# Building the diagonal tables of B for the second scan direction by DMA, through an image in DRAM

### What does this kernel compute?

```python
def _selective_scan(u, dt, A, B, C, D):
    def step(h, inp):
        u_t, dt_t, B_t, C_t = inp
        dA = jnp.exp(dt_t[..., None] * A)
        h = h * dA + dt_t[..., None] * B_t[:, None, :] * u_t[..., None]
        y = jnp.einsum('bdn,bn->bd', h, C_t)
        return (h, y)
    _, ys = jax.lax.scan(step, h0, xs)
    return jnp.moveaxis(ys, 0, 2) + u * D[None, :, None]
```

### Which lines change?

The four spreads of direction 1 leave GpSimd. In their place an image of the tables, `d_img`, lies in DRAM. GpSimd clears a tile `blank` at the start; a DMA writes it over the whole image (four groups of 128 x 456 numbers) behind the broadcast loads of C of direction 0. When `bT` of direction 1 is there, two DMAs write its numbers onto the diagonals of the image, in cells of 8 numbers (2 samples x 4 states); then four DMAs load the image's groups into `D1`. For this, a position's 8 numbers lie side by side in `D1` (order position, sample, state), where they were in runs of 57 positions before (order sample, state, position); the matmuls of direction 1 so read their moving operand with a stride of 8 numbers. ScalarE writes `bT` in the order group, sample, state. The loads of C of direction 1 are put between the new DMAs. Direction 0 is unchanged.

```diff
--- before.py
+++ after.py
@@ -50,7 +50,6 @@
 PE_AT = {'var': 8, 'gate': (9, 11), 'x_proj': 5, 'dt_proj': 6, 'dt_last': 7, 'dtu': (10, 11, 12), 'skip': (15, 20)}
 ACT_AT = {'var': 9, 'gate': (11, 15), 'silu': 5, 'rows': 6, 'first': 7, 'exp': 8, 'log': 9, 'turned': (11, 13, 14), 'dx': (11, 15), 'woutc': 15}
 DVE_AT = {'s1': (15, 16), 's2': 17, 'dt': (19, 21, 23)}
-POOL_AT = (5, 6, 11, 15)
 SPREAD0 = (0, 2, 4)
 SOFT = ((0, 1), (1, DK))
 STEPS = len(SOFT)
@@ -66,7 +65,7 @@
 
 
 def fusion_block(nc, pat_in, wtok_in, c96_in, txt_in, win_in, c128_in, wdt_in, wout_in, wqk_in, wv_in, wp_in, wg2_in,
-                 qc_in, mask_in, back_in, out, c_rows):
+                 qc_in, mask_in, back_in, out, c_rows, d_img):
     ctx = ExitStack()
     with ctx:
         def sb(name, shape, dtype=F32):
@@ -107,6 +106,7 @@
         one = sb("one", [128, 1])
         warm = sb("warm", [128, 512], BF16)
         minus = sb("minus", [128, 128], BF16)
+        blank = sb("blank", [128, HALF * B * STATES])
         eye = sb("eye", [128, HALF])
         negA = sb("negA", [128, 2, DK, NS])
         D0 = sb("D0", [128, GROUPS * B * STATES * HALF])
@@ -196,13 +196,20 @@
 
             return k // 2 + 1 if k < TURNED else TURNED // 2 + k - TURNED + 1
 
+        def img_diagonal(h):
+
+            cell, row = B * STATES, HALF * B * STATES
+            return bass.AP(d_img.tensor, 64 * h * row, [[row + cell, HALF], [128 * row, GROUPS], [1, cell]])
+
         def lanes(x):
 
             return x.rearrange("p (h c) -> p h c", c=HALF)
 
         def diag_b(d):
 
-            return (D0, D1)[d][:].rearrange("p (q b n c) -> p q b n c", q=GROUPS, b=B, n=STATES)
+            if d:
+                return D1[:].rearrange("p (q c b n) -> p q b n c", q=GROUPS, b=B, n=STATES)
+            return D0[:].rearrange("p (q b n c) -> p q b n c", q=GROUPS, b=B, n=STATES)
 
         CEN, VAR, PROJ = (5, 4), 7, (6, 0, 1, 3)
         SCORES, VALUES, PROB_T, HEADS = (0, 1), (6, 2), (4, 3), (0, 1)
@@ -246,8 +253,8 @@
 
         names = ("val0 val1 head att01 att2 mask_bias rstdS masked sc1 lnA lnO conv00 conv01 ld_pat ld_wtok0 ld_wtok1 ld_96 "
                  "ld_txt ld_win ld_winz ld_128 ld_wdt ld_wout ld_tail const zero_col ones cen tap warm minus eye "
-                 "patch tok mean cenM cenA sqA varA varT lnT rstdT rstdA inp xinc conv conv2 diagc0 diagc1 cv1 xcs xp rows0 rows1 "
-                 "c_out c_in0 c_in1 c_in2 c_in3 negA0 negA bt bT0 bT1 D0 D1 turn dT0 dT1 dT2 dTd dx skip "
+                 "blank img cells d1_0 d1_1 d1_2 d1_3 patch tok mean cenM cenA sqA varA varT lnT rstdT rstdA inp xinc conv conv2 diagc0 diagc1 cv1 xcs xp rows0 rows1 "
+                 "c_out c_in0 c_in1 c_in2 c_in3 negA0 negA bt bT0 bT1 D0 turn dT0 dT1 dT2 dTd dx skip "
                  "attz dtp xabs xexp xlog w s1 s2 dtv dtuv bu bu_half dA hs hc hc_last ysum ysum_last yturn tail yg0 yg1 ygT back0 back1 zp zs "
                  "opc cenO sqO varO rstdO xnO qke g1e glp gm1 gm2 gex wmean woutc small vp q0 sc mx "
                  "pe_ pn ptp pte mix zc fin0 fin1 outd scaled proj").split()
@@ -273,15 +280,39 @@
                 sp.dma_start(dst[:], src).then_inc(s["ld_tail"], 16)
             sp.dma_start(wg2[HD:CM, :], wg2_in).then_inc(s["ld_tail"], 16)
 
-            for d in range(2):
+            def c_store(d):
                 sp.wait_ge(s["rows%d" % d], 1)
                 sp.dma_start(c_rows[d].rearrange("n (x c) -> n x c", c=HALF), rows[NS:2 * NS, d, :, 0:HALF])\
                   .then_inc(s["c_out"], 16)
+
+            def c_fetch(d, k):
+                n0, n1 = ((0, STATES), (STATES, NS))[k]
                 sp.wait_ge(s["c_out"], 16 * (d + 1))
-                for k, (n0, n1) in enumerate(((0, STATES), (STATES, NS))):
-                    sp.dma_start(cbc[:, d, n0:n1, :],
-                                 c_rows[d:d + 1, n0:n1, :].to_broadcast([128, n1 - n0, NT]))\
-                      .then_inc(s["c_in%d" % (2 * d + k)], 16)
+                sp.dma_start(cbc[:, d, n0:n1, :], c_rows[d:d + 1, n0:n1, :].to_broadcast([128, n1 - n0, NT]))\
+                  .then_inc(s["c_in%d" % (2 * d + k)], 16)
+
+            def img_fetch(q):
+                sp.wait_ge(s["cells"], 32)
+                sp.dma_start(D1[:, q * HALF * B * STATES:(q + 1) * HALF * B * STATES], d_img[q]).then_inc(s["d1_%d" % q], 16)
+
+            c_store(0)
+            c_fetch(0, 0)
+            c_fetch(0, 1)
+            sp.wait_ge(s["blank"], 1)
+            sp.dma_start(d_img.rearrange("q p n -> p q n"),
+                         blank[:].rearrange("p (o n) -> p o n", o=1).to_broadcast([128, GROUPS, HALF * B * STATES]))\
+              .then_inc(s["img"], 16)
+            c_store(1)
+            sp.wait_ge(s["img"], 16)
+            sp.wait_ge(s["bT1"], 1)
+            for h in range(2):
+                sp.dma_start(img_diagonal(h), bT[64 * h:64 * h + HALF, 1, :].rearrange("p (q x) -> p q x", q=GROUPS))\
+                  .then_inc(s["cells"], 16)
+            c_fetch(1, 0)
+            img_fetch(0)
+            c_fetch(1, 1)
+            for q in range(1, GROUPS):
+                img_fetch(q)
             sp.wait_ge(s["tail"], 1)
             sp.wait_ge(s["fin1"], CK)
             sp.dma_start(out[1, :, 0:ROW], fin[:, 1, :]).then_inc(s["outd"], 16)
@@ -308,6 +339,8 @@
             gp.memset(xnO[:], 1.0).then_inc(s["ones"], 1)
             gp.memset(g1[:], 1.0).then_inc(s["ones"], 1)
             gp.memset(fin[:, :, CK * T:ROW], 0.0).then_inc(s["tail"], 1)
+            gp.memset(blank[:], 0.0).then_inc(s["blank"], 1)
+            gp.wait_ge(s["blank"], 1)
             gp.wait_ge(s["ones"], 3)
             gp.wait_ge(s["tail"], 1)
             gp.memset(att[HD:128, :, 1, :], 0.0).then_inc(s["attz"], 1)
@@ -338,18 +371,18 @@
             gp.wait_ge(s["tap"], 2)
             y = bt(tap[:, 0, :])[:, :, 0:T - 1]
             gp.tensor_tensor(y, y, bt(tap[:, 1, :])[:, :, 1:T], ALU.add).then_inc(s["tap"], 1)
-            def spread(d, q):
-
-                b_cols = bT[:, d, :].rearrange("p (b n o) -> p b n o", b=B, o=1)
-                gp.tensor_tensor(diag_b(d)[:, q], eye[:].rearrange("p (x y c) -> p x y c", x=1, y=1)
+            def spread(q):
+
+                b_cols = bT[:, 0, :].rearrange("p (b n o) -> p b n o", b=B, o=1)
+                gp.tensor_tensor(diag_b(0)[:, q], eye[:].rearrange("p (x y c) -> p x y c", x=1, y=1)
                                  .to_broadcast([128, B, STATES, HALF]),
                                  b_cols[:, :, q * STATES:(q + 1) * STATES, :].to_broadcast([128, B, STATES, HALF]),
-                                 ALU.mult).then_inc(s["D%d" % d], 1)
+                                 ALU.mult).then_inc(s["D0"], 1)
 
             gp.wait_ge(s["eye"], 1)
             gp.wait_ge(s["bT0"], 1)
             gp.wait_ge(s["dtuv"], 1)
-            spread(0, 0)
+            spread(0)
 
             def weigh(k, n):
 
@@ -363,7 +396,7 @@
                 n = 2 if k < TURNED else 1
                 if k // 2 in SPREAD0 and k % 2 == 0:
                     gp.wait_ge(s["dtuv"], DK)
-                    spread(0, 1 + SPREAD0.index(k // 2))
+                    spread(1 + SPREAD0.index(k // 2))
                 d, q, _, _ = unit_of(k)
                 gp.wait_ge(c_load(d, q), 16)
                 gp.wait_ge(s["hs"], k + n)
@@ -375,9 +408,6 @@
                 if k >= 2 * NHB:
                     gp.wait_ge(s["ysum"], times(k - 2 * NHB))
                 weigh(k, n)
-                if k // 2 in POOL_AT:
-                    gp.wait_ge(s["bT1"], 1)
-                    spread(1, POOL_AT.index(k // 2))
 
             gp.wait_ge(s["ld_tail"], 112)
             gp.tensor_copy(maskb[:], mask[:]).then_inc(s["mask_bias"], 1)
@@ -490,7 +520,9 @@
                     ac.activation(rows[0:NX, 1, :, 0:HALF], lanes(bank(TURN, NX)), ACT.Copy).then_inc(s["rows1"], 1)
                 if m == ACT_AT["first"]:
                     ac.wait_ge(s["bt"], 2 * B)
-                    ac.activation(bT[:, 1, :], bank(TURN, 128, B * NS), ACT.Copy).then_inc(s["bT1"], 1)
+                    ac.activation(bT[:, 1, :].rearrange("p (q b n) -> p b q n", q=GROUPS, b=B),
+                                  bank(TURN, 128, B * NS).rearrange("p (b q n) -> p b q n", q=GROUPS, b=B), ACT.Copy)\
+                      .then_inc(s["bT1"], 1)
                     ac.wait_ge(s["dtp"], DK + 2)
                     ac.wait_ge(s["s2"], STEPS)
                     ac.activation(flat(spe[:, 0:2, :]), bank(PREP, 128, 2 * NT), ACT.Abs).then_inc(s["xabs"], 1)
@@ -948,7 +980,7 @@
                     if q == 0:
                         pe.wait_ge(s["dTd"], i + 1)
                     if i == 0:
-                        pe.wait_ge(s["D1"], q + 1)
+                        pe.wait_ge(s["d1_%d" % q], 16)
                 half_input(2 * m + 1, 1).then_inc(s["bu_half"], 1)
                 half_input(2 * m, 0).then_inc(s["bu_half"], 1)
 
@@ -1314,7 +1346,8 @@
             for k, v in per_core[0].items()]
```

(3 more changed lines are left out.)

### What does the profiler show before the change?

The page is one execution under the profiler, slowest core; times in us unless marked ns, Lnnn a source line. Parts: engine busy times, 40 slices in busy tenths (PEclk is TensorE's granted clock), DMA queues, the critical chain, the costliest instruction groups (busy, mean ns, idle before and its releaser), DMA issues.

```text
span 106.6 us, 2310 instructions; the slowest of 8 cores (104.7 to 106.6 us)
## 1 busy us (share of the span) xinstructions
PE 90.6 (85%) x854; PEld 63.3 (59%) x854; DVE 78.0 (73%) x133; ACT 73.7 (69%) x182; POOL 64.2 (60%) x62
## 2 busy tenths in 40 slices
PE   5996979988989799989899779767977899998840
PEld 1383962844456567666556647554854698676640
DVE  0003099799999786899999999989999732688420
ACT  4000768799999969999997999999920106928510
POOL 7500955130699999987666999999999400300000
PEclk9999999999999999999999999999999999999999
DMA  3989660108870000398000000000000000000010
GB/s 80 224 213 255 147 145 24 31 0 131 241 335 0 6 0 6 97 271 329 13 0 0 6 0 0 0 6 0 0 0 6 0 0 0 6 0 0 0 49 27
DMA packets 3420, 7.05 MB, mean 66 GB/s; under 512 B 1248, under 2 KB 2275, under 8 KB 3152
## 3 DMA queue, kind: packets, MB, share of 16 engines
q1 hardware_dynamic: 3296, 6.81, 23.2%
q10 hardware_dynamic: 112, 0.09, 0.3%
HBM read 6.68 MB, written 0.21 MB: 65 GB/s over the span
## 4 chain that ended last, share of the span: by engine, by line
PE 53%; DVE 19%; POOL 10%; DMA 9%; issue 4%; ACT 1%; DVEq 0%; POOLq 0%
PE ps L862 51%; POOL hc L359 10%; DVE hs L701 8%; DMA cbc<-c_rows 6%; DMA c_rows<-rows 3%; DVE xc L632 2%; DVE spr L725 1%; DVE prob L841 1%; PE ps L1120 1%; DVE wmean L637 1%; DVE xin L620 1%; DVE nmax L812 1%; DVE zT L749 1%; POOL warm L296 1%; PE ps L1137 0%
## 5 line engine op out<-in xcount | busy, mean ns | idle before, releaser
L701 DVE TENSOR_TENSOR_SCAN hs<-dA,ps 128x456 f32<-128x456 f32 x48 | 49.4, 1085 | 2.7 <-PE ps L862 2.2
L359 POOL TENSOR_TENSOR hc<-hs,cbc 128x912 f32<-128x912 f32 (+1 forms) x25 | 45.1, 1828 | 4.8 <-DVE dtu L736 2.7
L412 ACT ACTIVATE dA<-dt,negA 128x226 f32<-128x226 f32 x96 | 37.2, 473 | 0.6 <-DVE dt L732 0.6
L862 PE MATMUL ps<-D,early 57*128 57x228 f32 x192 | 30.3, 393 | 3.2 <-DVE hs L701 2.4
L862 PE MATMUL ps<-c,hc 64*114 64x64 f32 (+1 forms) x360 | 21.0, 226 | 4.0 <-POOL hc L359 3.5
L862 PEld LDWEIGHTS ps<-c,hc 64*114 64x114 f32 (+1 forms) x360 | 17.0, 132 | 11.8 <-POOL hc L359 8.1
L862 PEld LDWEIGHTS ps<-D,early 57*128 57x128 f32 x192 | 14.6, 186 | 7.8 <-DVE hs L701 4.4
L344 POOL TENSOR_TENSOR D<-eye,bT 128x456 f32<-128x456 f32 x8 | 7.6, 949 | 6.6 <-DVE dtu L683 6.6
L862 PE MATMUL ps<-warm 128*128 128x512 bf16 (+1 forms) x36 | 9.0, 381 | 1.3 <-POOL warm L296 1.3
L319 POOL TENSOR_TENSOR D<-c 128x512 f32<-128x512 f32 x3 | 3.1, 1038 | 6.3 <-DMA c<-in_c 6.3
L442 ACT ACTIVATE sq<-cenA 96x228 f32<-96x228 f32 x2 | 0.7, 385 | 8.4 <-DVE cenA L614 8.4
(11 more groups left out here) (170 smaller groups left out, 131.7 us busy)
## 6 DMA issues: line engine op xcount, KB each, us to landing
cbc<-c_rows SPq DMA_DIRECT2D x2, 1368.0 KB, 9.8
cbc<-c_rows SPq DMA_DIRECT2D x2, 456.0 KB, 5.9
early<-in_wtok SPq DMA_DIRECT2D x2, 288.0 KB, 4.5
win<-in_win SPq DMA_DIRECT2D x2, 288.0 KB, 6.7
wqk<-in_wqk SPq DMA_DIRECT2D x1, 312.0 KB
wout<-in_wout SPq DMA_DIRECT2D x1, 288.0 KB, 6.9
c<-in_c SPq DMA_DIRECT2D x1, 262.0 KB, 6.5
early<-in_pat SPq DMA_DIRECT2D x1, 216.0 KB, 2.6
```

The costliest lines, as they stand in the source:

```text
L359: gp.tensor_tensor(o.rearrange("p (b n t) -> p b n t", b=n, t=T), x.rearrange("p (b n t) -> p b n t", b=n, t=T), c, ALU.mult).then_inc(s[" ...
L412: ac.activation(dst[:, n, :, lo:hi], bt(dt[:, d, i, :])[:, :, lo:hi], ACT.Exp, scale=negA[:, d, i, q * STATES + n:q * STATES + n + 1]).the ...
L701: ve.tensor_tensor_scan(o, a, b_, 0.0, op0=ALU.mult, op1=ALU.add).then_inc(s["hs"], 1)
L862: return pe.matmul(o, w, x, start=start, stop=stop, **kw)
```

### What were the times without the change?

| | |
|---|---|
| median of 3 runs | 107.82 us (107.67 to 108.83) |
| the profiled execution: its own time, and its span | 108.36 us, 106.6 us (slowest of 8 cores; the others 104.7 to 105.9) |
| granted TensorE clock of that core | full speed (2.4 GHz) in every slice |
| busy over the span | PE 85%, DVE 73%, ACT 69%, POOL 60% |
| chain that ended last | PE 53%, DVE 19%, POOL 10%, DMA 9% |
| busy from 28 to 84 us (56 us) | PE 49.07, DVE 52.99, ACT 48.06, POOL 51.56 |
| busy from 60 to 80 us (20 us, direction 1) | PE 16.29, DVE 19.42, ACT 17.42, POOL 20.00 |
| start of the copy of B's rows of direction 1 into `bT` | 41.14 us |
| start of the first scan run of direction 1's blocks | 56.90 us |

### What did the forecast say?

VectorE's scans were taken to set the pace from 56.9 to near 82 us. With a free stride, 107.8 - 0.4 us gave 107.4 us; it predicted 107.5 us, range 106.8 to 112.0.

### What happened to the run time?

Slower: a run takes 2.0% more time than it did.

| | before | after |
|---|---|---|
| median | 107.75 us (107.67 to 108.83, 4 runs) | 110.16 us (110.06 to 110.4, 4 runs) |
| ratio | | 1.0199, 95% interval 1.0154 to 1.0245: slower, by an amount that can't be told from 2% |
| from the start of the first scan to the start of the last copy behind the scans (`zs`), median of the 8 cores of the profiled execution | 60.07 us | 62.30 us |

It explains 2.23 of the 2.41 us.

The account below looks back on a forecast made before the run.

Parts of the forecast that it names:

- a stride that costs nothing: Direction 1's table matmuls: the strided read adds no time, so the sum is 107.8 - 0.4 = 107.4 us.
- a clear cost: Direction 1's table matmuls: the strided read clearly costs time; given about one chance in three.
- the other side: Direction 1's table matmuls: 1.7 times as long, 0.84 us more a block, 0.46 us beyond the slack; kernel 113.3 us.
- The time that this would cost: Direction 1's 12 blocks: matmuls slowed by the stride add 5.5 us to 107.8 us, giving 113.3 us.
- The free time of TensorE: Where the change acts: TensorE has 3.7 us free in 20 us, 0.38 us a block.
- The gain from taking the spreads away: VectorE's scans: 3.8 us off GpSimd wins back at most the 0.46 us wait and perhaps some tenths; 0.4 us taken.
- a follower of the scans: GpSimd, from 56.9 to near 82 us: full but not pacing, 2.0 us of products per block against 2.06 of scans.
- most waits of VectorE TensorE's own work: VectorE's other waits, in its 2.7 us: most are for TensorE's own work, so perhaps only some tenths come back.
- The other two spreads: GpSimd: two of the four removed spreads, 0.949 us each, run among direction 0's last blocks.
- The DMAs in time: Direction 1's tables: first there near 50 us, wanted near 55; others by 60, wanted near 62; late table one in ten.

### Why was the prediction wrong, and where it was right?

**The main cause.** The kernel got slower, 107.75 to 110.16 us, because TensorE reads direction 1's tables of B, its moving operand, with a stride of 8 numbers (32 bytes). A pair of its fp32 matmuls of 57 x 228 rose from 0.60 us to 1.02 us, TensorE's work on a block (one of the 12 steps of direction 1, with two such pairs) from about 1.5 to 2.25 us, and TensorE took over the pace of direction 1, 24.20 us of matmuls in one piece. Put alone into the kernel before, with the spreads kept (GpSimd's operations that make the tables) and no image in DRAM, the strided read took 110.23 us beside 108.3 us, a ratio of 1.018 where the whole change has 1.020; the whole change with a dense read took 106.57 us beside the same 108.3 us.

**Which case was taken for the likeliest: wrong.** The prediction built its sum, 107.4 us, on a stride that costs nothing, and gave a clear cost one chance in three. This is the step that failed. No matmul of the kernel before read its moving operand with a step over neighbours, so no row could show the price; a term of which no row speaks and that touches 48 of 96 table matmuls was given too little weight. It measured 0.42 us a pair (0.60 to 1.02), and made TensorE the limit.

**The mechanism of the other side: right, and its size per matmul too.** The prediction's second case was a stride that does cost: matmuls 1.7 times as long, 0.84 us more a block, beyond TensorE's free time, at 113.3 us. The records say 0.60 to 1.02 us for a pair, the factor 1.7, and TensorE as the new limit. No row gave the 1.7: it was a guess that came out.

**The time that this would cost: more than twice too high.** For that case the prediction added 5.5 us; the kernel took 2.41 us more. The free time of TensorE was taken as 0.38 us a block, from 16.3 us busy in 20 us. But records overlap at their ends: a pair is listed with 0.66 us, yet the next group starts 0.49 us after its start (65.61 to 66.10 us, dense read). From start to start a dense half block, one pair and the sums behind it, took 0.75 us (65.61 to 66.36), a block 1.5 us, against 24.95 us for the 12 blocks of scans before, 2.08 us each; so by this estimate some 0.58 us were free. Six small matmuls a block that did nothing useful and held TensorE for 0.44 us, put into the kernel before, cost nothing (60.12 against 60.07 us from the first scan to the last copy behind the scans). With the stride a half block took 1.12 to 1.13 us (69.63, 70.75, 71.88), 0.75 us more a block, not 0.84. 1.5 + 0.75 - 2.08 = 0.17 us over the pace, 2.0 us in 12 blocks. The scans of direction 1 really took 2.9 us longer (27.8 us in place of 24.9, the same on all cores to 0.1 us): two of the blocks, in which TensorE has a few small matmuls more, took 2.50 us, which adds 0.5 us, and the remaining 0.4 us wasn't traced. Behind the scans about 0.8 us came back (3.0 us up to the last copy in place of 3.7 to 3.9), as VectorE's last two products, which now ran when GpSimd was done, took 1.15 us in place of 1.88. With some 0.2 us before direction 1's scans, the stretch from the first scan to the last copy grew by 2.23 us.

**The gain from taking the spreads away: wrong in size, hidden in the end.** The prediction put it at 0.4 us: it called GpSimd a follower of the scans, and most waits of VectorE TensorE's own work. But just before VectorE's wait of 0.46 us TensorE had itself waited for a product of GpSimd, in the kernel before:

```profile
70.73 0.44 PE L862 MATMUL ps<-c,hc 64*114 64x64 f32 x8 [0.75 <-POOL hc L359]
```

GpSimd was at the limit itself: in the kernel before it worked without a gap for 25.33 us, its 14 last products and two spreads, and with the spreads gone and a dense read the same products took 23.94 us. The other two spreads, which the prediction placed among the last blocks of direction 0, ran in its middle, at 41.87 and 44.72 us, and the part before direction 1 got no shorter without them (31.4 us on most cores, before and with the dense read). From the first scan to the last copy that was worth 1.33 us (60.07 to 58.74). With the stride it was worth 0.30 us (62.60 with the spreads, 62.30 without), as TensorE was then the limit. So against the dense read on the same image the stride cost 3.56 us (58.74 to 62.30); the kernel before shows only 2.23 us of it, as it had not had the gain of 1.33 us.

**The DMAs in time: right.** The prediction had the first table of direction 1 in SBUF near 50 us and wanted near 55 us. It landed at 49.1 us and was first read at 53.65 us; the write of the blank image took 10.8 to 14.1 us on the 8 cores and had from 23.6 to 42.1 us (core 0), when the next writes to the image were issued; with all of it in place and a dense read the kernel was faster than before.

### What carries over to other kernels?

A layout that suits the DMA is paid for by whoever reads the table more often: before the order of an SBUF tile is changed, look at the innermost step of every matmul that reads it, and keep it to 2 fp32 numbers or fewer (here a step of 2 numbers cost 0.02 us a pair, one of 4 or 8 about 0.4 us). The dense read and the step of 2 were run for their time alone; an image that serves them would need smaller cells in DRAM, and what its DMAs cost wasn't tried. Free time of TensorE is read from the starts of successive groups, not from busy time, and work taken from one engine is worth little once another sets the pace (here 0.30 us in place of 1.33).

### What did the runs show of the hardware?

The price of the step sets in sharply: matmuls with a moving operand of fp32 in steps of 8 bytes ran at 0.68 us a pair, of 16 bytes at 1.06 us, of 32 bytes at 1.07 us, at a granted clock of full speed (2.4 GHz) in all three.

VectorE's last two products, which read two tiles from SBUF, took 1.26 and 0.70 us beside work of GpSimd in the kernel before, and 1.15 us together in the kernel after, where GpSimd was done:

```profile
L744 DVE TENSOR_TENSOR hc<-hs,cbc x2: 700/980/1260, 81.8 to 83.0; 128x456 f32<-128x456 f32 x2
...
L776 DVE TENSOR_TENSOR hc<-hs,cbc x2: 608/617/626, 85.5 to 86.0; 128x456 f32<-128x456 f32 x2
```

The Trainium skill, "SBUF — State Buffer", section "Who interferes with whom", says that a VectorE instruction with two SBUF inputs contends with a GpSimd instruction that reads SBUF. The trace agrees: the slow one of 1260 ns ran beside GpSimd's last product and cast, the two of 608 and 626 ns beside nothing. No run here took this contention away alone.
